# Adding the last expert of each layer tile by tile, with the second layer's gate between two lower halves

### Which function is being tuned?

```python
x = x + 0.5 * ffn(layernorm(x))      # 8 experts, the best 2 weighted, all 8 computed
x = x + attention(layernorm(x))      # 16 heads of 8, rotary
x = x + 0.5 * ffn(layernorm(x))

def ffn(x):
    gate_scores = softmax(x @ Wg + bg)
    topk_scores, topk_idx = top_k(gate_scores, 2)
    topk_scores = topk_scores / (sum(topk_scores) + 1e-08)
    combine_w = einsum('bsk,bske->bse', topk_scores, one_hot(topk_idx, 8))
    for e in range(8):
        h = gelu(x @ W1[e] + b1[e])          # 128 -> 512
        y = h @ W2[e] + b2[e]                # 512 -> 128
        output = output + y * combine_w[..., e:e + 1]
```

### Which lines change?

The last expert of each layer is no longer scaled by the broadcast row. ScalarE copies its output with the bias added, in four tiles of 128 columns; TensorE transposes each tile into its own bank; VectorE multiplies it by the tokens' own weight (0.5 times the gate's, one scalar per partition) and adds it to x. The sum of the other seven experts is turned and added to x ahead of that. The seven filler products ahead of the last turn go, four stay at the end and write another bank. In the second layer VectorE's gate work stands between the first expert's two lower halves instead of behind them, TensorE turns the weights ahead of the first output product instead of behind it, and ScalarE copies them one unit earlier.

```diff
--- before.py
+++ after.py
@@ -49,7 +49,7 @@
 
 BUSY_FFN = 4, 12
 BUSY_LOGITS = 1, 3
-BUSY_TAIL = 7, 4
+BUSY_TAIL = 4
 BUSY = {("turn_xn",): 6, ("turn_max",): 1}
 BUSY |= {("max", 1, n): 1 if n < 4 else 2 for n in range(8)}
 BUSY_EARLY, BUSY_SCORES = 4, 4
@@ -336,6 +336,7 @@
         second_part = ph.sb("second_part", [P, CT, E])
         numerator = ph.sb("numerator", [P, CT, E])
         comb = ph.sb("comb", [P, CT, E])
+        last_weight = ph.sb("last_weight", [P, CT])
 
         c_rows = ph.sb("c_rows", [E, CH])
         c_wide = ph.sb("c_wide", [P, C_RING, CH])
@@ -344,6 +345,12 @@
         y_ps = ph.psum("y_ps", [P, 2, CH])
         t_ps = ph.psum("t_ps", [P, CH])
         g_bank = ph.psum("g_bank", [P, CH])
+
+        y_last = y_part[:, LAST % 2, :]
+
+        def last_ps(t):
+
+            return h_ps[:, t, 0:P]
 
         def own_pair(n):
             return h_ps[:, 2 * n:2 * n + 2, :]
@@ -378,6 +385,10 @@
         gelu_done = ph.sem("gelu_done")
         c_stored = ph.sem("c_stored")
         c_copied = [ph.sem(f"c_copied{s}") for s in range(C_RING)]
+        y_taken = ph.sem("y_taken")
+        y_turned = ph.sem("y_turned")
+        sums_added = ph.sem("sums_added")
+        half_ready = ph.sem("half_ready")
         bias_filled = ph.sem("bias_filled")
         bias_added = ph.sem("bias_added")
         gelu_loaded = ph.sem("gelu_loaded")
@@ -593,6 +604,9 @@
 
             def gate_combine(k):
                 dve.tensor_tensor(comb[:, :, :], numerator[:, :, :], wide(reciprocal[:, :]), ALU.mult).then_inc(comb_ready, 1)
+                if k == NCH - 1:
+                    dve.wait_ge(comb_ready, NCH)
+                    dve.tensor_scalar(last_weight[:, :], comb[:, :, E - 1], 0.5, None, ALU.mult).then_inc(half_ready, 1)
 
             def scale_result(i):
                 k, e = divmod(i, E)
@@ -672,11 +686,11 @@
                     for n in range(UNITS):
                         if i > 0:
                             hidden_low(i - 1, n)
+                        if not first and (e, n) == (1, 0):
+                            gate_weights(0)
+                            gate_combine(0)
                         if n == 0 and i > LAG and not (not first_chunk and e == LAG):
                             sum_result(i - LAG - 1)
-                    if not first and e == 1:
-                        gate_weights(0)
-                        gate_combine(0)
                     if not first_chunk and e == 2:
                         add_result(k - 1)
                         if first and last:
@@ -727,9 +741,20 @@
             if first:
                 for n in range(OWN_FIRST):
                     own_maximum(n)
-            scale_result(LAST)
-            sum_result(LAST)
-            add_result(NCH - 1)
+            def add_tiles():
+                k = NCH - 1
+                dve.wait_ge(t_filled, t_use("y", k) + 1)
+                dve.tensor_tensor(x_all[:, tokens(k)], x_all[:, tokens(k)], t_ps[:, :], ALU.add).then_inc(sums_added, 1)
+                dve.wait_ge(sums_added, 1)
+                dve.wait_ge(half_ready, 1)
+                for t in range(CT):
+                    at = slice(k * CH + t * P, k * CH + (t + 1) * P)
+                    dve.wait_ge(y_turned, t + 1)
+                    ins = dve.scalar_tensor_tensor(x_all[:, at], last_ps(t), last_weight[:, t:t + 1], x_all[:, at], ALU.mult, ALU.add)
+                    if t == CT - 1:
+                        ins.then_inc(t_drained, 1)
+
+            add_tiles()
 
         @block.scalar
         def _(act):
@@ -794,7 +819,7 @@
                             act.activation(xn_t[:, 0, part(0)], t_ps[:, :], ACT.Copy).then_inc(kept.xhi_ready, 1)
                         if i > 0:
                             hidden_high(i - 1, n)
-                        if first_chunk and (e, n) == ((GATE_AT, 0) if first else (GATE_AT + 1, 1)):
+                        if first_chunk and (e, n) == (GATE_AT + (not first), 0):
                             gate_out(0, t_use("gate", -1))
                         if not last and (e, n) == (E - 1, UNITS - 1):
                             gate_out(k + 1, t_use("gate", k))
@@ -802,6 +827,12 @@
             bodies(body)
             for n in range(UNITS):
                 hidden_high(LAST, n)
+            act.wait_ge(w2_done, LAST + 1)
+            act.wait_ge(y_added, added(LAST - 2))
+            for t in range(CT):
+                at = slice(t * P, (t + 1) * P)
+                act.activation(y_last[:, at], y_ps[:, LAST % 2, at], ACT.Identity,
+                               bias=kept.b_col[:, E * HC + E - 1:E * HC + E]).then_inc(y_taken, 1)
 
         @block.tensor
         def _(pe):
@@ -835,7 +866,7 @@
                 turn(n, lambda t: pe.transpose(t_ps[0:E, t * P:(t + 1) * P], comb[:, t, :], ident))
 
             def turn_result(k):
-                pe.wait_ge(y_added, added(k * E + E - 1))
+                pe.wait_ge(y_added, added(k * E + E - 1 - (k == NCH - 1)))
                 turn(t_use("y", k), lambda t: pe.transpose(t_ps[:, t * P:(t + 1) * P], y_sum[:, k, t * P:(t + 1) * P], ident))
 
             def first_product(k, e):
@@ -930,10 +961,10 @@
                         wait(pe, swapped_read, e - 5)
                         project(pe, kept, t_ps[:, :], m, 0).then_inc(t_filled, 1)
                         project(pe, kept, g_bank[:, :], m + 2, 0).then_inc(swapped_filled, 1)
+                    if not first and e == GATE_AT + 1:
+                        turn_gate(0, t_use("gate", -1))
                     if i >= LAG:
                         second_product(i - LAG)
-                    if not first and e == GATE_AT + 1:
-                        turn_gate(0, t_use("gate", -1))
                     if not last and e == 2:
                         turn_xn(k + 1, t_use("xn", k))
                     if not last and e == 3:
@@ -957,11 +988,14 @@
                 for n in range(OWN_FIRST):
                     own_maximum(n)
             second_product(LAST)
-            if first:
-                keep_busy(pe, h_ps[:, HC - 1, :], kept.w_hi[:, 0, 0:P], kept.w_hi[:, 0, 0:CH], BUSY_TAIL[0])
             turn_result(NCH - 1)
             if first:
-                keep_busy(pe, h_ps[:, HC - 1, :], kept.w_hi[:, 0, 0:P], kept.w_hi[:, 0, 0:CH], BUSY_TAIL[1])
+                pe.wait_ge(own_max_read, OWN_FIRST)
+            for t in range(CT):
+                pe.wait_ge(y_taken, t + 1)
+                pe.transpose(last_ps(t), y_last[:, t * P:(t + 1) * P], ident).then_inc(y_turned, 1)
+            if first:
+                keep_busy(pe, y_ps[:, 0, :], kept.w_hi[:, 0, 0:P], kept.w_hi[:, 0, 0:CH], BUSY_TAIL)
 
 
 def attention_phase(nc, tag, kept):
```

### What does the profiler show before the change?

The page is one execution under the profiler, slowest core; times in us unless marked ns, Lnnn a source line. Parts: engine busy times, 40 slices in busy tenths (PEclk is TensorE's granted clock), DMA queues, the critical chain, the costliest instruction groups (busy, mean ns, idle before and its releaser), DMA issues. The chain is left out here.

```text
span 302.2 us, 3927 instructions; the slowest of 8 cores (301.3 to 302.2 us)
## 1 busy us (share of the span) xinstructions
PE 284.1 (94%) x1321; PEld 190.3 (63%) x1321; DVE 229.0 (76%) x421; ACT 193.1 (64%) x289; POOL 38.4 (13%) x38
## 2 busy tenths in 40 slices
PE   7788999999999998799999999999989999989993
PEld 3456888888888875475545545455333667768871
DVE  3599999687879998899899898898520453648684
ACT  1598786886886622730766676676789337949760
POOL 4010090000100003690000010001010018000000
PEclk9999999999999999999999999999999999999997
DMA  5856918133220211021110011000000000053301
GB/s 135 232 136 110 312 51 141 23 73 62 36 52 20 60 27 28 1 46 28 28 33 0 18 24 47 2 0 10 2 0 9 2 1 0 2 156 77 47 1 35
DMA packets 14373, 15.61 MB, mean 52 GB/s; under 512 B 2130, under 2 KB 8954, under 8 KB 14226
## 3 DMA queue, kind: packets, MB, share of 16 engines
q1 hardware_dynamic: 14354, 15.37, 21.6%
HBM read 12.70 MB, written 0.31 MB: 43 GB/s over the span
## 5 line engine op out<-in xcount | busy, mean ns | idle before, releaser
L755 ACT ACTIVATE ffn_h<-ffn_h_ps,kept_b_col 128x512 f32<-128x512 f32 x96 | 61.4, 695 | 28.8 <-PE ffn_h_ps L102 23.9
L617 DVE TENSOR_TENSOR ffn_h_lo<-ffn_h,ffn_h_hi 128x1024 fp32r<-128x1024 f32 x48 | 58.4, 1222 | 19.1 <-ACT ffn_h_hi L761 19.0
L1355 ACT ACTIVATE kept_region<-attn_all_ps 128x512 f32<-128x512 f32 x96 | 50.6, 607 | 30.7 <-PE attn_all_ps L1466 30.4
L1214 DVE TENSOR_REDUCE kept_neg_max_part<-attn_all_ps 128x1 f32<-128x512 f32 x96 | 60.1, 682 | 7.2 <-PE attn_all_ps L1430 7.0
L102 PE MATMUL ffn_h_ps<-kept_turned,kept_w_hi 128*128 128x512 f32 x192 | 64.4, 400 | 0.9 <-ACT ffn_h L755 0.8
L761 ACT ACTIVATE ffn_h_hi<-ffn_h 128x1024 fp32r<-128x1024 f32 x48 | 51.1, 1068 | 0.9 <-PE ffn_y_ps L102 0.9
L102 PEld LDWEIGHTS ffn_h_ps<-kept_turned,kept_w_hi 128*128 128x128 f32 x192 | 36.0, 189 | 11.4 <-ACT ffn_h L755 2.4
L102 PE MATMUL ffn_y_ps<-ffn_h_hi,kept_w_hi 128*128 128x512 f32 x96 | 38.7, 403 | 2.0 <-DVE ffn_h_lo L617 1.9
L102 PE MATMUL ffn_h_ps<-kept_turned,kept_w_lo 128*128 128x512 f32 x96 | 37.2, 397 | 0.9 <-DVE kept_w_lo L633 0.9
L102 PE MATMUL ffn_y_ps<-ffn_h_lo,kept_w_hi 128*128 128x512 f32 x96 | 37.7, 393 | 0.0
L102 PE MATMUL ffn_y_ps<-ffn_h_hi,kept_w_lo 128*128 128x512 f32 x96 | 37.5, 391 | 0.0
(11 more groups left out here) (166 smaller groups left out, 328.4 us busy)
## 6 DMA issues: line engine op xcount, KB each, us to landing
ffn_c_wide<-combine_weights SPq DMA_DIRECT2D x24, 256.0 KB, 4.7
kept_region<-in_W SPq DMA_DIRECT2D x16, 256.0 KB, 6.2
kept_rope<-in_rope SPq DMA_DIRECT2D x1, 1024.0 KB, 9.0
kept_x_all<-in_x SPq DMA_DIRECT2D x2, 256.0 KB, 5.0
kept_turned<-kept_high_k SPq DMA_DIRECT2D x24, 16.0 KB
kept_region<-in_W SPq DMA_DIRECT2D x1, 320.0 KB, 4.5
kept_first_query<-kept_high_q SPq DMA_DIRECT2D x4, 64.0 KB, 2.1
attn_query<-kept_high_q SPq DMA_DIRECT2D x4, 64.0 KB, 2.2
```

Source lines behind the costliest of these rows:

```text
L617: dve.tensor_tensor(h_lo[:, i % 2, c], h[:, i % H_RING, c], h_hi[:, i % 2, c].bitcast(F32), ALU.subtract).then_inc(lo_ready, 1)
L755: act.activation(h[:, i % H_RING, c, :], h_ps[:, c, :], ACT.Gelu_apprx_tanh, bias=kept.b_col[:, e * HC + c:e * HC + c + 1]).then_inc(gelu_ ...
L1214: dve.tensor_reduce(neg_max_part[:, h, q, j:j + 1], a_bank(n), AX.X, ALU.max, negate=True).then_inc(a_drained, 1)
L1355: act.activation(prob[:, k % 2, pair * PAIR + n, :], s_bank(g * EXPS + PAIR * p + n), ACT.Exp, scale=SCALE).then_inc(exp_done, 1)
```

### What were the times without the change?

| | |
|---|---|
| median of 3 runs | 304.02 us (303.74 to 304.56) |
| the profiled execution | 304.03 us, span of its slowest core 302.2 us |
| spans of the cores | 301.3 to 302.2 us |
| busy: PE, DVE, ACT | 94%, 76%, 64% |
| granted clock, first layer's end (98.00 to 116.20) | 1.00 |
| granted clock, second layer's gate (250 to 271) | 1.00 |
| PE busy in 264.00 to 271.00 | 6.03 of 7.00 us |
| PE busy in 296.50 to 302.20 | 0.66 of 5.70 us |
| first lower half of the second layer on VectorE | 255.90, for 1.22 us |
| second lower half; start of PE's first output product | both 258.00 |
| VectorE's gate operations (L584 to L595) | 259.14 to 260.23 |
| ScalarE's upper half L761 before the third expert's second GELU unit | 258.95, for 1.12 us |
| four additions of 128x128 on VectorE (L1307) | 0.89 us together |
| ScalarE, copy of 128x512 out of PSUM (L742) | 0.60 us |
| first instructions of attention on DVE and PE | 116.24 |

### What was predicted before the run?

TensorE was taken to bound both expert layers. Savings of 0.7, 0.8 and 1.1 us, 2.6 us in all, less about 0.1 us for a small extra operation, gave 301.5 us, expected between 300.6 and 302.9.

### Did it help?

Faster: a run takes 0.98% less time than it did.

The changed kernel takes 301.1 us (median; 300.52 to 301.24) against 303.88 us of the kernel before in the same comparison: ratio 0.9902, 95% interval 0.9889 to 0.9914, so 1.0% faster. The profiled execution's slowest core spans 299.4 us (302.2 before).

The account below looks back on a forecast made before the run.

Parts of the forecast that it names:

- three savings: Second layer's gate 0.7 us, second layer's end 0.8 us, first layer's end 1.1 us; together 2.6 us.
- The gate: Second layer: gate operations between the lower halves, ScalarE's copy earlier, TensorE's 0.97 us miss gone; net 0.7 us saved.
- a new wait for the weights: Second layer: TensorE, ready at 258.0, waits about 0.25 us for the weights before its second product.
- The 0.1 us put down for the one extra small operation: Cost of about 0.1 us for the small extra operation, taken off the summed savings of 2.6 us.
- The first layer's end: The sum's addition follows the maximum, tiles end near 114.65; about 1.1 us saved, all handed on to attention.
- The second layer's end: ScalarE copies four tiles while the other experts' sum is added; four additions follow until 298.7; 0.8 us saved.
- The risk named for the slower side: As attention starts, transposes wait, the granted clock falls, 3 to 4 us run at half speed: 305.2 us; slower 0.03.

### Why was the prediction right?

The prediction said 301.5 us as a sum of three savings; the kernel takes 301.1 us, 2.8 us under its median before. All three savings are there, in the places named. Two were under-estimated and one over-estimated. That the total came so close is in part luck. By medians over the cores the three savings make 3.3 us, where 2.6 us were forecast, and the median span of the cores fell by 3.2 us (301.8 to 298.6). The time is that of the slowest core, which fell by 2.8 us only: in the profiled execution after the change the two slowest cores had a granted clock of 0.91 over their first 20 us, against 1.00 on the others, and were 0.7 to 1.1 us behind them when they came to the first layer's end, the first of the three places.

**The main cause.** Waiting was taken out at three places; no product whose result is used was taken off TensorE (284.1 us busy before, 284.7 after). By medians over the cores: 1.33 us in the second layer, where the broadcast weights no longer come late; 1.24 us at the first layer's end and 0.69 us at the second's, where the last expert no longer passes through scaling, summing and turning in series. With the gate's moves alone the kernel took 0.996 of its time before, with the two ends alone 0.9927, with both 0.9902. The stretches add up on the slowest cores of the two profiled executions: +0.36 us until the first layer's end, then -1.24 there, -0.16 in attention, -1.06 in the second layer and -0.69 at its end make -2.79 us of the 2.8 us between their spans.

**The gate: mechanism right, size too small.** The prediction gave the early rows of weights 0.7 us: 0.97 us of TensorE's idle time less 0.25 us of a new wait for the weights. On the slowest cores it was 1.06 us in the stretch from the second layer's first statistics to the start of its last output product. Two terms were off. The idle time of 0.97 us was no measure of the delay. Where the first row happened to arrive in time with the gate in its old place (two cores of the kernel before without its seven fillers), this stretch took 51.62 us, against 52.85 us on the core that was read: the delay was 1.23 us. All of it arose at the matmul with the 0.97 us in its row and the one behind it. Counted from the first statistics that matmul started at 27.46 us, and at 26.32 us where nothing was late, which is 1.14 us: a matmul's span of 0.39 us overlaps the next one, which starts 0.23 us behind it when nothing holds it, and the idle time counts only from the span's end. The one behind then followed after 0.31 us instead of 0.23. The gate's new place costs 51.79 - 51.62 = 0.17 us, not 0.25. The larger error was to read one core: the first row was used 25.43 us into the layer there, on the others at 25.16 to 25.88 us, and TensorE's wait was 0.71 to 1.44 us. The stretch was 52.57 to 53.31 us before and is 51.77 to 51.83 us now: the change also took away the differences from core to core. The 0.1 us put down for the one extra small operation is not seen as a loss of its own: in the second layer it lies within the 0.17 us.

**What made the rows early.** The prediction had the copy by ScalarE move from 261.99 to 260.0; it moved 2.1 us, measured from the layer's start (18.77 to 16.65). That slot is what counts. With VectorE's and TensorE's moves kept and only the copy put back to its place behind the second unit of the third expert, the copy started at 18.76 us again, and on the five cores whose loads were as slow as before the stretch was 53.07 to 53.61 us. ScalarE works in a fixed order; weights that are ready early wait for their slot in it. The other two moves are needed to fill the early slot, by the rows of the kernel before: there VectorE had the weights ready at 17.0 us and TensorE had turned them at 18.2 us, both behind the 16.65 us at which the early copy starts. No run put either of them back alone. The runs also give the limit. In the new order a first use at 24.38 us cost nothing, at 24.65 us it cost 0.3 us, and from there the stretch grew by about as much as the row was later (1.3 us at 25.67 us). The changed kernel uses the row at 23.03 to 24.05 us, so on its worst core only about 0.3 us are in hand.

**The first layer's end: mechanism right, size a little small.** Counted from the start of the attention maximum, VectorE's last tile was forecast to end at 2.95 us and ended at 2.97. The saving was put at 1.1 us, the shift of VectorE's end. But before the change VectorE was not last: the fillers ended at 115.94 and attention started 0.30 us behind them, while VectorE had ended at 115.74. Now VectorE is last and attention starts 0.33 us behind it. The stretch from the maximum to attention's first statistics fell from 4.54 to 3.30 us, 1.24 us.

**The second layer's end: size a little large.** 0.8 us were forecast, 0.69 us came. The four multiply-adds of 128 columns take 1.13 us where the prediction had about 0.96. They and the addition ahead of them stand on VectorE without a gap, so these 0.17 us go straight into the end; the addition itself ended about 0.07 us earlier than forecast, which gave some of it back. By the Trainium skill, "VectorE: DVE Perf Modes", section on the TRN2 errata, operations that read SBUF pay a fixed extra latency per instruction, so many small tiles pay it each time and one large tile once. The multiply-adds read x from SBUF and the turned tile from PSUM. The trace agrees in direction: four of 128 columns take 1.13 us, one scale-and-add of 512 columns 0.75 us.

**Not the tiling.** With one copy of 512 columns for the four, and all transposes behind it, the second layer's end took 2.80 us instead of 2.75, and the kernel 0.9899 of the time before, the same as the change. The overlap of ScalarE and TensorE hides behind VectorE's addition of the other seven experts.

**The risk named for the slower side was real, but the change does not meet it.** The prediction named, with 0.03 for slower, a fall of the granted clock as attention starts. The changed kernel keeps 1.00 from 112 to 116 us on all eight cores, and TensorE's wait there is 0.41 to 0.43 us. Dropping the seven fillers from the kernel before, with nothing moved up in their place, left TensorE 2.25 us without work. On two cores the clock was 0.50 in the next 2.5 us, and the layer's end took 5.77 instead of 4.54 us there; on two more it fell somewhat later, and one of these lost 2.1 us in attention; on the other four it stayed at 1.00. The kernel took 1.0015 (1.0004 to 1.0026) of its time before. So the fillers did guard the clock as long as TensorE waited, and the change could drop them because it took the wait away.

**Left open.** Attention itself became 0.17 us shorter. By the median of the cores it was 126.75 to 126.82 us in the four kernels with the changed ends and 126.89 to 126.97 us in the three without them. On the slowest cores 0.13 us of it arise at one point, 95 us into attention, far from either end; why is not known.

### What carries over to other kernels?

When something crosses from one engine to another through a third, look for the slot that the third gives it: making the input ready earlier was worth nothing here until that slot moved. Read a stall on all cores before pricing it, as a wait that ends with a DMA differs from core to core, and price it by the distance between two starts, not by the idle time in the row. Filler products stand for a wait; take them out together with the wait. Taken out alone they gained nothing here and lowered the clock on four of eight cores.

### What did the runs show of the hardware that was not expected?

The flight of the same 256 KB broadcast row, from its issue to its first use, differs between cores and runs at the same place in the program: 4.28 to 5.24 us on two cores of the changed kernel (260.93 to 265.21, 260.14 to 265.38), 5.10 us on core 5 of the kernel with the ends alone, but 3.21 us on core 3 of the kernel without the seven fillers:

```profile
263.22 7.24 SPq L436 DMA_DIRECT2D ffn_c_wide<-combine_weights  x6
266.43 0.75 DVE L602 SCALAR_TENSOR_TENSOR ffn_y_sum<-ffn_y_ps,kept_b_col,ffn_c_wide 128x512 f32<-128x512 f32 x1 [3.92 <-DMA ffn_c_wide<-combine_weights]
```

In that run core 2, its neighbour, entered the second layer at 243.84 and core 3 at 242.31, each from its own start. Over the seven kernels profiled, in the 16 pairs of neighbours (0 and 1, 2 and 3, and so on) that entered within 0.3 us of each other the first row took 4.35 to 5.36 us; in the three pairs that entered 1.2 to 1.5 us apart it took 3.21 to 4.43 us. By the Trainium skill, "HBM Reference", section on the specifications, the two cores of a pair share one memory's bandwidth. That would fit, if the neighbours are such pairs, but the fit is loose: in the changed kernel with the copy put back late, core 6 entered 4 us behind core 7 and its row still took 5.35 us (266.53 to 271.88), while core 7's took 3.46 us. The entries count from each core's own start, not on one clock, and no run here varied the neighbour's traffic by itself, so this stays a guess.
